# An audio tower on one core: layer 2 with its operands exchanged, and the edge between two groups in a new order

## The chip, the cores and the metric

One core of one Trainium2 chip runs one program. The metric is the device time of one execution in microseconds (us). Before the change it is 1043.96 us, the median of three runs (1043.05 to 1044.25).

## The reference, cut to what matters

Each of 64 sequences of 375 tokens with 256 features goes through two levels of a wavelet low-pass with stride 2 (99 tokens remain), then attention with 16 heads behind a layer norm, then a three-layer network with weights of +1 and -1 behind a second layer norm. Both have a residual.

```python
h = _L0_tok_ref(x, L0_tok_h0)
h = h + _L0_attn_ref(_layernorm(h), Wq, Wk, Wv, Wu, bu)
h = h + _L0_ffn_ref(_layernorm(h), k0, k1, k2, s0, s1, s2)
# _L0_ffn_ref
h = s0 * _conn_dense(k0, concatenate([x, -x]))   # 512 -> 1024
h = s1 * _conn_dense(k1, relu(h) * 2)            # 1024 -> 1024
h = s2 * _conn_dense(k2, relu(h) * 2)            # 1024 -> 256
```

## The kernel before

The sequences go in 16 groups of 4 (GB = 4); a group has 4 x 99 = 396 token columns (N). The program is written engine by engine: each of the five engine blocks has a function `group`, and every operation waits on counting semaphores by hand. Group numbers 2 to 13 are a hardware loop, the others are unrolled. There is no planner: the order of the calls in each block is the order on that engine, and each engine works strictly in that order.

What belongs to one call of `group(g)`: attention of group g, in four periods of one sequence each; the network of group f = g - 1, whose layer 1 (8 output tiles, cut into quarters of four matmuls by `fill`) fills those periods; the rows of group g + 1 (wavelet, norm, projections); and layer 2 of group f - 1 = g - 2. Ahead of the four periods lies the **edge**: the last sequence of the group before finishes its attention there (o_back, o_turn, project, y2_turn), layer 2 of group g - 2 fills the gaps, and then layer 0 of group f runs through (8 tiles of four matmuls, one every 396 columns).

All values of the network are split into a high and a low float16 part, so each product is made twice, and each tile that TensorE leaves in PSUM is read by ScalarE (the high part) and then by VectorE (the low part) before its bank is free.

The names that the change and the prediction touch:

- TensorE. `dwt` (L414, the wavelet as float32 matmuls), `y1_turn` (L420, transposes the normed row), `values` (L406), `scores` (L513) and `scores_T` (L533, L536), `attend` (L561), `o_back` (L569, four transposes of the attention's result, stationary 128x99, against the identity), `o_turn` (L420), `project` (L406), `y2_turn` (L420), `layer0` (L604), `layer1` (L620), `layer2` (L632). In `layer2` the activations a1h, a1l are stationary (128x99) and the weights w2 move (256 columns), so the output stands with tokens on the partitions: 4 sequences x 8 chunks x 2 parts.
- ScalarE. `oU_copy` (L948), `oT_copy` (oh, L962), `y2_high` (L968), `high0` and `high1` (L975, L981), `norm1` and `norm2` (L851, L858), `h_copy` (L845), `high_part` (kh, L937).
- VectorE. `norm_o` (rden L1293, o L1297), `o_lower` (ol, L1170), `residual` (h2, L1308), `stats1`, `center1`, `stats2`, `center2`, `top` (the row maximum, L1277), `y2_low` (L1327), `low` (L1333), `low_part` (ql, kl), `finish` (L1343, scales layer 2's result and adds the residual).
- GpSimd. `power1` and `power2` (the reciprocal root, L1523, L1528), `rope` (turned, roped, L1556, L1560), `add_bias` (L1534).
- SyncE. `store` and `keep_h2` wait for `finish`; behind them in its queue come the X loads and the h_tok rows of three sequences (`next_rows`), then the heads of qMh; `lay_heads` of qMl (8 DMAs) starts the group's queue and waits for q_low.

The last period of a group with a following one (`heads`) also makes the next group's q and k (`qk`) and the wavelet of the first sequence of the group after it; before the change it ends like this:

```python
fill(s, 6)
if heads:
    if ahead:
        pe.wait_ge(v_copied, n + GB)
        dwt(g + 2, 0)
    pe.wait_ge(h2_done, n)
    y2_turn(n - 1)
fill(s, 7)
attend(g, s, front, ahead, again)
```

Of the kernel before, what the change touches and what calls it, by code (L numbers as in the profile page):

```python
# [61 lines left out]
GB = 4  # L62
# [29 lines left out]
def build(nc, x, h0, Wq, Wk, Wv, Wu, bu, k0, k1, k2, s0, s1, s2, rope_cos, rope_sin, out):  # L92
    with ExitStack() as ctx:
# [82 lines left out]
        h2_prev = sb("h2_prev", [128, GB, D])  # L176
        st2 = sb("st2", [128, 6])
# [42 lines left out]
        l0_done, l1_done, l2_done = sem("l0_done"), sem("l1_done"), sem("l2_done")  # L220
        h_copied, y1T_copied, v_copied = sem("h_copied"), sem("y1T_copied"), sem("v_copied")
# [143 lines left out]
        def _(pe):  # L365
# [174 lines left out]
            def attend(g, s, front, ahead, again):  # L540
# [44 lines left out]
            def layer0(f, m, again, again_v, rows):  # L585
# [12 lines left out]
                elif m != 3 and again:  # L598

                    pe.wait_ge(fin_done, 2 * f - (m == 0))  # L600
# [24 lines left out]
            def layer2(f, b, c0=0, c1=C2):  # L625
                if b == 0 and c0 == 0:
                    pe.wait_ge(lo1, C2 * f + C2 - 1)
                for c in range(c0, c1):
                    if b == 0 and c == C2 - 1:
                        pe.wait_ge(lo1, C2 * f + C2)  # L630
                    for part in (a1h, a1l):
                        mm = pe.matmul(pF[b // 2][0:T, (b % 2) * D:(b % 2) * D + D], part[:, c, b * T:(b + 1) * T], w2[:, c, :],  # L632
                                       start=(c == 0 and part is a1h), stop=(c == C2 - 1 and part is a1l))
                if c1 == C2:
                    mm.then_inc(l2_done, 1)

            def group(g, attn, front, ahead, ffn):
# [3 lines left out]
                if later:  # L641
                    layer2(f - 1, 0, 0, 4)
# [25 lines left out]
                if later:  # L668
                    layer2(f - 1, 2, 4, C2)
# [54 lines left out]
                def period(s, heads):  # L724
# [19 lines left out]
                    fill(s, 3)  # L744
                    if s:
# [904 lines left out]
```

## Time and profile before

| | before |
|---|---|
| median of three runs | 1043.96 us |
| profiled execution | 1042.72 us |
| its span in the profile | 1040.8 us |
| TensorE busy (its weight loads) | 992.0 us (677.1 us) |
| VectorE, ScalarE, GpSimd busy | 677.7, 477.5, 248.4 us |
| mean granted clock of TensorE | 0.985 |
| DMA traffic | 60.22 MB |

A row of a timeline gives the start in us from the span's start, the length in us, engine, line, operation, what is written from what, shapes and count; in brackets the idle time of the engine before it and what ended it. Matmuls overlap: a matmul's length is its latency, and the distance from one start to the next is what it costs in a dense stream. The busy time of a group of rows counts overlapping rows once.

### The profile page before, as it was taken

What the parts mean: (1) busy time and instruction counts of PE and PEld (TensorE: products, weight loads), DVE (VectorE), ACT (ScalarE), POOL (GpSimd) and SP (SyncE); (2) the same over time, 40 slices, a digit from 0 to 9 for tenths busy, and PEclk for the clock granted to TensorE, in tenths of its full rate; (3) what the DMA queues carried; (4) which work ended last, traced back from release to release, by engine and by line L of the source; (5) the groups of instructions that cost most, each with busy time, mean ns of one, the idle gap of its engine ahead of it and who ended that gap; (6) DMA issues with size and microseconds to landing.
All of it is one profiled execution on the core that took longest, in us unless ns stands there. A gap on an engine that the chain in (4) does not pass through costs nothing.

```text
span 1040.8 us, 30433 instructions
## 1 busy us (share of the span) xinstructions
PE 992.0 (95%) x11152; PEld 677.1 (65%) x11152; DVE 677.7 (65%) x1617; ACT 477.5 (46%) x974; POOL 248.4 (24%) x343
## 2 busy tenths in 40 slices
PE   5787999999999999999999999999999999999998
PEld 2564676666766666676666667666666766667665
DVE  6766667666766766676666667666665766666642
ACT  2544445444454544445444544544445454444331
POOL 3324041311304032140403214140221314022000
PEclk9698999999999999999999999999999999999999
DMA  8321212131221203112120311312031130101010
GB/s 223 90 81 48 75 33 85 29 91 39 57 79 30 83 25 88 44 50 85 30 84 24 88 45 47 88 28 85 23 88 47 44 91 12 48 6 48 1 33 16
DMA packets 73228, 60.22 MB, mean 58 GB/s; under 512 B 13600, under 2 KB 73184, under 8 KB 73184
## 3 DMA queue, kind: packets, MB, share of 16 engines
q1 hardware_dynamic: 70784, 58.14, 19.7%
q10 hardware_dynamic: 2400, 1.49, 0.6%
q8 instruction: 28, 0.46, 0.2%
q14 instruction: 16, 0.13, 0.0%
HBM read 33.63 MB, written 6.49 MB: 39 GB/s over the span
## 4 chain that ended last, share of the span: by engine, by line
issue 60%; PE 18%; POOL 15%; DVE 3%; ACT 1%; POOLq 1%; DMA 0%; ACTq 0%; DVEq 0%
PE pF L620 7%; POOL turned L1556 5%; POOL h_bias L1534 4%; POOL roped L1560 3%; PE pF L632 2%; POOL rs L1528 2%; POOL rs L1523 2%; PE pF L604 1%; PE pM L406 1%; PE pM L420 1%; PE pO L561 1%; PE pO L406 1%; PE pA L533 1%; PE pM L569 1%; DVE mx L1277 1%
## 5 line engine op out<-in xcount | busy, mean ns | idle before, releaser
L620 PE MATMUL pF<-a0h,w 128*128 128x396 f16 x1024 | 339.5, 332 | 0.0
L620 PE MATMUL pF<-a0l,w 128*128 128x396 f16 x1024 | 337.3, 329 | 0.0
L620 PEld LDWEIGHTS pF<-a0h,w 128*128 128x128 f16 x1024 | 99.2, 97 | 74.6 <-issue 11.5
L1528 POOL TENSOR_TENSOR rs<-ve,half 99x1 f32<-99x1 f32 x64 | 35.1, 548 | 420.1 <-DVE ve L1317 420.1
L620 PEld LDWEIGHTS pF<-a0l,w 128*128 128x128 f16 x1024 | 99.8, 97 | 54.3
L955 ACT ACTIVATE ET<-pA,back 99x792 f32<-99x792 f32 x128 | 111.1, 917 | 26.9 <-PE pA L536 26.9
L1333 DVE SCALAR_TENSOR_TENSOR a1l<-pF,a1h 128x396 f16<-128x396 f32 x128 | 72.6, 567 | 71.5 <-ACT a1h L981 70.2
L632 PE MATMUL pF<-w,a1h 128*99 128x256 f16 x512 | 118.5, 275 | 0.0
L981 ACT ACTIVATE a1h<-pF 128x396 f16<-128x396 f32 x128 | 63.6, 497 | 118.5 <-PE pF L620 118.5
L632 PE MATMUL pF<-w,a1l 128*99 128x256 f16 x512 | 117.3, 273 | 0.0
L1277 DVE TENSOR_REDUCE mx<-pA 99x16 f32<-99x1584 f32 x64 | 115.1, 1799 | 1.2 <-PE pA L513 0.4
L1523 POOL TENSOR_TENSOR rs<-ve,half 128x1 f32<-128x1 f32 x64 | 35.6, 556 | 241.7 <-DVE ve L1179 241.7
L1556 POOL TENSOR_TENSOR turned<-turned,sinT 128x396 f32<-128x396 f32 x64 | 61.3, 957 | 84.4 <-DVE turned L1260 84.4
L632 PEld LDWEIGHTS pF<-w,a1h 128*99 128x99 f16 x512 | 64.1, 125 | 7.6 <-issue 5.8
L1308 DVE SCALAR_TENSOR_TENSOR h<-pM,back,h_bias 99x256 f32<-99x256 f32 x64 | 30.7, 480 | 57.6 <-PE pM L406 57.6
L858 ACT ACTIVATE y<-h,nb,rs 99x256 f32<-99x256 f32 x64 | 38.4, 600 | 64.6 <-DVE nb L1323 64.6
L1560 POOL TENSOR_TENSOR roped<-roped,turned 128x396 f32<-128x396 f32 x64 | 65.7, 1027 | 5.0
L632 PEld LDWEIGHTS pF<-w,a1l 128*99 128x99 f16 x512 | 64.2, 125 | 0.0
L875 ACT COPY V<-pO 99x256 f32<-99x256 f32 x58 | 21.6, 372 | 90.6 <-PE pO L406 87.5
L561 PE MATMUL pO<-ET,V 99*32 99x99 f32 x2048 | 57.4, 252 | 0.0
L561 PEld LDWEIGHTS pO<-ET,V 99*32 99x32 f32 x2048 | 43.3, 109 | 20.4 <-issue 20.2
L1534 POOL TENSOR_TENSOR h_bias<-h_tok,bu_b 99x256 f32<-99x256 f32 x64 | 47.4, 742 | 0.0
(191 smaller groups left out, 2031.7 us busy)
## 6 DMA issues: line engine op xcount, KB each, us to landing
X<-in_x_dram SPq DMA_DIRECT2D x128, 128.0 KB, 2.2
X<-in_x_dram SPq DMA_DIRECT2D x64, 112.0 KB, 2.0
h_prev<-h SPq DMA_DIRECT2D x64, 99.0 KB
out_dram<-ob SPq DMA_DIRECT2D x64, 99.0 KB
X<-in_x_dram SPq DMA_DIRECT2D x64, 96.0 KB, 2.1
h_tok<-h_blk SPq DMA_DIRECT2D x192, 25.0 KB
qMl<-ql SPq DMA_DIRECT2D x128, 24.8 KB, 1.9
qMh<-qh SPq DMA_DIRECT2D x124, 24.8 KB, 1.9
```

Of the source, the lines that this page charges most:

```text
L561: mm = pe.matmul(pO[32 * j:32 * j + 32, q * T:(q + 1) * T], V[0:T, s, q * QH + j, :], ET[0:T, PAIR * (q % 2) + j // PAIR, at:at + T], star ...
L620: mm = pe.matmul(pF[m % 2][:, 0:N], w1[:, c, m * 128:(m + 1) * 128], part[:, c, :], start=(c == 0 and part is a0h), stop=(c == C1 - 1 and ...
L632: mm = pe.matmul(pF[b // 2][0:T, (b % 2) * D:(b % 2) * D + D], part[:, c, b * T:(b + 1) * T], w2[:, c, :], start=(c == 0 and part is a1h), ...
L955: nc.scalar.activation(ET[0:T, half, :], pA[0:T, half, 0:BW], ACT.Exp, scale=back[0:T, 0:1]).then_inc(exp_done, 1)
L981: nc.scalar.activation(a1h[:, m, :], pF[m % 2][:, 0:N], ACT.Relu).then_inc(hi1, 1)
L1277: nc.vector.tensor_reduce(mx[0:T, :].rearrange("p (j i) -> p j i", j=RT)[:, :, 0:BH], pA[0:T, :, 0:BW].rearrange("p j (i t) -> p j i t", i ...
L1333: nc.vector.scalar_tensor_tensor(al[:, m, :], p[:, 0:N], 0.0, ah[:, m, :], ALU.max, ALU.subtract).then_inc(lo, 1)
L1523: nc.gpsimd.tensor_tensor(rs1[:, :], ve1[:, :], half[:, :], ALU.pow).then_inc(rstd1, 1)
L1528: nc.gpsimd.tensor_tensor(rs2[0:T, :], ve2[0:T, :], half[0:T, :], ALU.pow).then_inc(rstd2, 1)
L1534: nc.gpsimd.tensor_tensor(h_bias[0:T, s, :], h_tok[0:T, s, :], bu_b[0:T, :], ALU.add).then_inc(hb_done, 1)
L1556: nc.gpsimd.tensor_tensor(tv, tv, sinT[:, i % 2, :].unsqueeze(1).to_broadcast([128, GB, T]), ALU.mult).then_inc(sin_done, 1)
L1560: nc.gpsimd.tensor_tensor(roped[:, i, :], roped[:, i, :], turned[:, i, :], ALU.add).then_inc(rk_done if i < 2 else rq_done, 1)
```

## The change

Layer 2 exchanges its operands for all groups but the last: the weights w2 become stationary (128x128) and the 396 token columns of the activations move, for two tiles of output features. The output then stands with features on the partitions. ScalarE copies each tile into a new buffer zT, TensorE transposes it back (`z_turn`, two times four transposes) in the next call's first period, behind the fourth and the seventh quarter of layer 1, and `finish` reads the transposed result from bank pM there, not at the edge. Layer 0's third wait is now on the copies. The last quarter of layer 1's tile 7 leaves the last period and is made at the edge in two halves. The wavelet of the sequence ahead moves behind attend and y2_turn, into bank pF[0]; its statistics (stats1, center1) and norm1 move to the edge. At the edge, VectorE's, ScalarE's and GpSimd's orders change along. The condition that another group follows with attention and that layer 2 is due is called `held`.

The diff, cut to its core:

```diff
@@ TensorE @@
-                elif ahead:
+                elif ahead and not again:
                     pe.wait_ge(h_copied, n + GB + 2)
...
-                    pe.wait_ge(fin_done, 2 * f - (m == 0))
+                    pe.wait_ge(zT_copied, DC * f - (m == 0))
...
+            def layer2_T(f, r, c0, c1):
+
+                if r == 0 and c0 == 0:
+                    pe.wait_ge(lo1, C2 * f + C2 - 1)
+                for c in range(c0, c1):
+                    if r == 0 and c == C2 - 1:
+                        pe.wait_ge(lo1, C2 * f + C2)
+                    for part in (a1h, a1l):
+                        mm = pe.matmul(pF[r][:, 0:N], w2[:, c, r * 128:(r + 1) * 128], part[:, c, :],
+                                       start=(c == 0 and part is a1h), stop=(c == C2 - 1 and part is a1l))
+                if c1 == C2:
+                    mm.then_inc(l2_done, 1)
+
+            def z_turn(f, r):
+
+                if r == 0:
+                    pe.wait_ge(zT_copied, DC * (f + 1))
+                else:
+                    pe.wait_ge(fin_done, 2 * f + 1)
+                for b in range(2 * r, 2 * r + 2):
+                    for c in range(DC):
+                        at = (b % 2) * D + c * 128
+                        mm = pe.transpose(pM[0:T, at:at + 128], zT[:, c, b * T:(b + 1) * T], ident[:, :])
+                mm.then_inc(z_turned, 1)
...
-                if later:
-                    layer2(f - 1, 0, 0, 4)
+                held = later and attn
+                if later and not attn:
+                    layer2_T(f - 1, 0, 0, 2)
+                if held:
+                    layer1(f - 1, C2 - 1, C1 - 2, C1 - 1)
                 if ffn:
                     pe.wait_ge(y2_lo, GB * g - 1)
                     o_back(GB * g - 1)
-                if later:
-                    layer2(f - 1, 0, 4, C2)
+                if held:
+                    layer1(f - 1, C2 - 1, C1 - 1, C1)
+                    if front:
+                        pe.wait_ge(h_copied, GB * g + GB + 1)
+                    layer2_T(f - 1, 0, 0, 2)
+                elif later:
+                    layer2_T(f - 1, 0, 2, 4)
...
                 if ffn:
                     o_turn(GB * g - 1)
-                if attn and (later or not ffn):
+                if attn and later:
                     scores(g, 0)
-                if front:
-                    if ffn:
-                        pe.wait_ge(oU_copied, GB * g)
-                        y1_turn(GB * g + GB)
-                if later:
-                    layer2(f - 1, 1)
+                if front and ffn and not later:
+                    pe.wait_ge(oU_copied, GB * g)
+                    y1_turn(GB * g + GB)
+                if held:
+                    layer2_T(f - 1, 0, 2, 4)
+                elif later:
+                    layer2_T(f - 1, 0, 4, C2)
                 if ffn:
                     project(GB * g - 1)
-                if later:
-                    layer2(f - 1, 2, 0, 4)
+                if held and front:
+                    pe.wait_ge(oU_copied, GB * g)
+                    y1_turn(GB * g + GB)
+                if held:
+                    layer2_T(f - 1, 0, 4, C2)
+                    layer2_T(f - 1, 1, 0, 2)
...
-                if later:
-                    layer2(f - 1, 2, 4, C2)
+                if later and not attn:
+                    layer2_T(f - 1, 1, 0, 2)
+                if held:
+                    layer2_T(f - 1, 1, 2, 4)
...
-                if later:
-                    layer2(f - 1, 3, 0, 4)
+                if later and not attn:
+                    layer2_T(f - 1, 1, 2, 4)
                 if ffn:
                     y2_turn(GB * g - 1)
                 if later:
-                    layer2(f - 1, 3, 4, C2)
+                    layer2_T(f - 1, 1, 4 if held else 4, C2)
...
                     if s:
                         pe.wait_ge(y2_lo, n - 1)
+                        if s == 1 and later:
+                            pe.wait_ge(fin_done, 2 * f)
                         o_back(n - 1)
...
                     fill(s, 3)
+                    if s == 0 and later:
+                        z_turn(f - 1, 0)
...
                     fill(s, 6)
+                    if s == 0 and later:
+                        z_turn(f - 1, 1)
+                    if not heads:
+                        fill(s, 7)
+                    attend(g, s, front, ahead, again)
                     if heads:
-                        if ahead:
-                            pe.wait_ge(v_copied, n + GB)
-                            dwt(g + 2, 0)
                         pe.wait_ge(h2_done, n)
                         y2_turn(n - 1)
-                    fill(s, 7)
-                    attend(g, s, front, ahead, again)
+                    if heads and ahead:
+                        pe.wait_ge(turn_done, 4 * g + 8)
+                        dwt(g + 2, 0, pF[0])
@@ ScalarE @@
+            def zT_copy(f, r, again):
+                act.wait_ge(l2_done, DC * f + r + 1)
+                if again and r == 0:
+                    act.wait_ge(z_turned, 2 * f)
+                nc.scalar.copy(zT[:, r, :], pF[r][:, 0:N]).then_inc(zT_copied, 1)
...
                 if ffn:
                     oT_copy(GB * g - 1, True)
+                if attn and ffn and front and later:
+                    norm1(GB * g + GB, 0)
...
                     y1T_copy(GB * g + GB, 0, g + 1)
+                if ffn and later:
+                    zT_copy(f - 1, 0, not isinstance(g, int) or g >= 3)
...
                     y2_high(GB * g - 1, GB - 1, f, later)
+                if ffn and later:
+                    zT_copy(f - 1, 1, False)
...
-                    if heads and ahead:
-                        h_copy(n + GB + 1, 0, g + 2, True)
-                    if heads:
-                        y2_high(n - 1, s - 1, g, ffn)
-                    if ffn:
+                    if ffn and not heads:
                         high1(f, 2 * s + 1, later)
...
                     oU_copy(n, s or ffn)
+                    if heads:
+                        y2_high(n - 1, s - 1, g, ffn)
+                    if heads and ahead:
+                        h_copy(n + GB + 1, 0, g + 2, True, pF[0])
...
                         high_part(g + 1, 1, True)
-                        if ahead:
-                            norm1(n + GB + 1, 0)
+                        high1(f, C2 - 1, later)
@@ VectorE @@
                 if ffn:
                     norm_o(GB * g - 1, True)
-                if attn and (not isinstance(g, int) or g):
+                if held and front:
+                    dve.wait_ge(y1_done, GB * g + GB)
+                    stats1(GB * g + GB, 0)
+                if attn and (not isinstance(g, int) or g) and not held:
                     low_part(g, 2)
                     low_part(g, 3)
                 if ffn:
                     o_lower(GB * g - 1)
-                if attn and front and ffn:
+                if held and front:
+                    center1(GB * g + GB, True)
+                if held:
+                    low(pF[1], hi1, C2 * f, a1h, a1l, C2 - 1, lo1)
+                    low_part(g, 2)
+                if attn and front and ffn and not held:
                     y1_lower(GB * g + GB, 0)
-                if attn and ffn:
+                if attn and ffn and not held:
                     low_part(g, 0)
                 if ffn:
                     residual(GB * g - 1, GB - 1, f, later, True)
                     stats2(GB * g - 1, GB - 1)
-                if ffn and later:
-                    finish(f - 1, 0, not isinstance(g, int) or g >= 3)
+                if held and front:
+                    y1_lower(GB * g + GB, 0)
                 if ffn:
                     center2(GB * g - 1, True)
+                if held:
+                    low_part(g, 3)
+                    low_part(g, 0)
                 if attn and ffn:
                     top(GB * g)
                 if ffn:
                     y2_low(GB * g - 1, GB - 1)
-                if ffn and later:
-                    finish(f - 1, 1, not isinstance(g, int) or g >= 3)
...
+                    if s == 0 and ffn and later:
+                        finish(f - 1, 0, not isinstance(g, int) or g >= 3, pM)
...
+                    if s:
+                        center2(n - 1, s > 1 or ffn)
                     if heads:
                         rope(g + 1, 1, True, pF[0])
-                    if s:
-                        center2(n - 1, s > 1 or ffn)
...
+                    if s == 0 and ffn and later:
+                        finish(f - 1, 1, not isinstance(g, int) or g >= 3, pM)
+                    if ffn and not heads:
                         low(pF[1], hi1, C2 * f + 2 * s + 2, a1h, a1l, 2 * s + 1, lo1)
@@ GpSimd @@
-                    if s and front:
+                    if s and rows:
                         add_bias(n - 1 + GB, s - 1, g + 1, True)
                     if heads:
                         rope(g + 1, 0)
                         rope(g + 1, 1)
+                        add_bias(n - 1 + GB, s - 1, g + 1, True)
                         if ahead:
                             power1(n + GB + 1)
```

## Rows read from the trace of the kernel before

**Rows 1.** The page, part 1: TensorE's busy time, share of the span, instructions.
```profile
PE 992.0 (95%) x11152; PEld 677.1 (65%) x11152; DVE 677.7 (65%) x1617; ACT 477.5 (46%) x974; POOL 248.4 (24%) x343
```

**Rows 2.** Busy times of one group: length, PE, PEld, DVE, ACT, POOL, clock, DMA.
```profile
464.87:525.89 61.02, 60.11 (x692) 41.09 (x693) 40.86 (x99) 29.15 (x60) 14.97 (x20) 1.00 0.20 58
```

**Rows 3.** Timeline of TensorE: first layer 0 matmul of the second and thirteenth group.
```profile
159.72 0.34 PE L604 MATMUL pF<-y2h,w 128*128 128x396 f16 x1
...
830.98 0.34 PE L604 MATMUL pF<-y2h,w 128*128 128x396 f16 x1
```

**Rows 4.** Timeline of TensorE at one edge: start, length, instruction, [idle before it].
```profile
511.75 0.64 PE L414 MATMUL pO<-X,wavA 100*32 100x256 f32 x8
...
512.70 0.33 PE L620 MATMUL pF<-a0h,w 128*128 128x396 f16 x1
...
513.47 0.89 PE L561 MATMUL pO<-ET,V 99*32 99x99 f32 x32
514.28 0.31 PE L632 MATMUL pF<-w,a1h 128*99 128x256 f16 x1
...
515.20 0.60 PE L569 MATMUL pM<-ident,oU 128*99 128x128 f32 x4
515.63 0.27 PE L632 MATMUL pF<-w,a1h 128*99 128x256 f16 x1
...
517.26 0.39 PE L420 MATMUL pM<-ident,o 99*128 99x99 f32 x2 [0.59 <-DVE o L1297]
...
517.91 0.44 PE L420 MATMUL pO<-ident,y 128*128 128x128 f32 x2
518.18 0.27 PE L632 MATMUL pF<-w,a1h 128*99 128x256 f16 x1
...
519.93 0.27 PE L406 MATMUL pM<-wTh,oh 128*99 128x256 f16 x1
...
525.89 0.34 PE L604 MATMUL pF<-y2h,w 128*128 128x396 f16 x1
...
529.08 0.33 PE L604 MATMUL pF<-y2l,w 128*128 128x396 f16 x1
```

**Rows 5.** Timeline of VectorE at the same edge.
```profile
516.49 0.26 DVE L1293 RECIPROCAL rden<-pM 99x16 f32<-99x16 f32 x1 [0.37 <-issue]
516.78 0.42 DVE L1297 TENSOR_TENSOR o<-pM,rden 99x256 f32<-99x256 f32 x1
...
518.12 0.36 DVE L1170 TENSOR_TENSOR ol<-pM,oh 128x198 f16<-128x198 f32 x1
...
520.96 0.48 DVE L1308 SCALAR_TENSOR_TENSOR h<-pM,back,h_bias 99x256 f32<-99x256 f32 x1 [1.31 <-PE pM L406]
...
523.50 1.80 DVE L1277 TENSOR_REDUCE mx<-pA 99x16 f32<-99x1584 f32 x1
```

**Rows 6.** Timeline of ScalarE at the same edge.
```profile
514.42 0.49 ACT L948 COPY oU<-pO 128x396 f32<-128x396 f32 x1 [0.35 <-PE pO L561]
...
516.16 0.60 ACT L851 ACTIVATE y<-h_blk,nb,rs 128x256 f32<-128x256 f32 x1 [0.23 <-DVE nb L1185]
517.76 0.33 ACT L962 CAST oh<-pM 128x198 f16<-128x198 f32 x1 [1.00 <-PE pM L420]
```

**Rows 7.** Timeline of SyncE's queue at the same edge.
```profile
520.17 5.19 SPq L309 DMA_DIRECT2D qMl<-ql  x8
```

**Rows 8.** Timeline of GpSimd at the same edge.
```profile
514.35 1.02 POOL L1560 TENSOR_TENSOR roped<-roped,turned 128x396 f32<-128x396 f32 x1
515.32 0.55 POOL L1523 TENSOR_TENSOR rs<-ve,half 128x1 f32<-128x1 f32 x1
522.53 0.55 POOL L1528 TENSOR_TENSOR rs<-ve,half 99x1 f32<-99x1 f32 x1 [6.66 <-DVE ve L1317]
```

**Rows 9.** Timeline of TensorE at the last edge.
```profile
1001.76 0.39 PE L420 MATMUL pM<-ident,y 99*128 99x99 f32 x2 [0.56 <-ACT y L858]
```

**Rows 10.** Groups by line: count, busy us, mean ns of one, idle before.
```profile
L569 PE MATMUL pM<-ident,oU 128*99 128x128 f32 x256 | 39.5, 278 | 0.9 <-DVE y2l L1327 0.8
```

More of the change, by code:

```diff
@@ L176, in build @@
         h2_prev = sb("h2_prev", [128, GB, D])
+        zT = sb("zT", [128, DC, N])
         st2 = sb("st2", [128, 6])
@@ L623, in layer1, with layer2 @@
                     mm.then_inc(l1_done, 1)
-            def layer2(f, b, c0=0, c1=C2):
-                if b == 0 and c0 == 0:
+            def layer2_T(f, r, c0, c1):
+                if r == 0 and c0 == 0:
                     pe.wait_ge(lo1, C2 * f + C2 - 1)
                 for c in range(c0, c1):
+                    if r == 0 and c == C2 - 1:
[15 more added lines that the diff above has]
+                mm.then_inc(z_turned, 1)
+            def layer2(f, b):
+                if b == 0:
+                    pe.wait_ge(lo1, C2 * f + C2 - 1)
+                for c in range(C2):
                     if b == 0 and c == C2 - 1:
@@ L631, in layer2 @@
                     for part in (a1h, a1l):
[L632 to L635, printed above, removed]
+                        mm = pe.matmul(pF[b // 2][0:T, (b % 2) * D:(b % 2) * D + D], part[:, c, b * T:(b + 1) * T],
+                                       w2[:, c, :], start=(c == 0 and part is a1h), stop=(c == C2 - 1 and part is a1l))
+                mm.then_inc(l2_done, 1)
             def group(g, attn, front, ahead, ffn):
@@ L645, in group @@
                     o_back(GB * g - 1)
-                if later:
-                    layer2(f - 1, 0, 4, C2)
+                if held:
[5 more added lines that the diff above has]
+                    layer2_T(f - 1, 0, 2, 4)
+                if attn and not ffn:
+                    scores(g, 0)
                 if ffn:
                     o_turn(GB * g - 1)
-                if attn and (later or not ffn):
+                if attn and later:
                     scores(g, 0)
-                if front:
-                    if ffn:
-                        pe.wait_ge(oU_copied, GB * g)
-                        y1_turn(GB * g + GB)
-                if later:
-                    layer2(f - 1, 1)
+                if front and ffn and not later:
[5 more added lines that the diff above has]
+                    layer2_T(f - 1, 0, 4, C2)
                 if ffn:
                     project(GB * g - 1)
-                if later:
-                    layer2(f - 1, 2, 0, 4)
+                if held and front:
[4 more added lines that the diff above has]
+                    layer2_T(f - 1, 1, 0, 2)
                 if attn and ffn:
@@ L812, in group @@
                             fill(s, u)
+                            if s == 0 and u in (3, 6):
+                                z_turn(f - 1, u // 6)
                 if ffn and not attn:
@@ L1334, in low, with finish @@
                                                ALU.max, ALU.subtract).then_inc(lo, 1)
-            def finish(f, r, again):
+            def finish(f, r, again, p, last=False):
                 two = slice(2 * r, 2 * r + 2)
-                dve.wait_ge(l2_done, GB * f + 2 * r + 2)
+                if last:
+                    dve.wait_ge(l2_done, DC * f + 2 * r + 2)
+                else:
+                    dve.wait_ge(z_turned, 2 * f + r + 1)
                 for b in range(2 * r, 2 * r + 2):
@@ L1349, in group @@
                 later = not isinstance(g, int) or g >= 2
+                held = attn and later
                 if ffn:
                     norm_o(GB * g - 1, True)
-                if attn and (not isinstance(g, int) or g):
+                if held and front:
+                    dve.wait_ge(y1_done, GB * g + GB)
+                    stats1(GB * g + GB, 0)
+                if attn and (not isinstance(g, int) or g) and not held:
                     low_part(g, 2)
@@ L1441, in period @@
                         y2_low(n - 1, s - 1)
-                        if ahead:
-                            dve.wait_ge(y1_done, n + GB + 1)
-                            stats1(n + GB + 1, 0)
                     if s == 1 and isinstance(g, int) and g == 1:
                         ffn_weights(10)
-                    if ffn:
+                    if s == 0 and ffn and later:
+                        finish(f - 1, 1, not isinstance(g, int) or g >= 3, pM)
+                    if ffn and not heads:
                         low(pF[1], hi1, C2 * f + 2 * s + 2, a1h, a1l, 2 * s + 1, lo1)
-                    if heads and ahead:
-                        center1(n + GB + 1, True)
                     if s and not heads:
@@ L1480, in group @@
                         low(pF[0], hi1, C2 * f + 2 * s + 1, a1h, a1l, 2 * s, lo1)
+                        if s == 0:
+                            finish(f - 1, 0, True, pM)
+                            finish(f - 1, 1, True, pM)
                         low(pF[1], hi1, C2 * f + 2 * s + 2, a1h, a1l, 2 * s + 1, lo1)
@@ L1483, in group @@
                     for r in range(2):
-                        finish(f, r, later)
+                        finish(f, r, later, pF[r], True)
             groups(dve, front0, group)
```

5 lines of the change are left out of this document (3 added, 2 removed).

## The prediction, made before the changed kernel ran

> **What bounds the kernel now.** I read the page first. TensorE is busy for 95% of the span [rows 1], so the question is whether the other 5% lies in the stretch that the change touches. The busy times of one whole group, from the first layer 0 matmul of one group to that of the next, answer it: 60.11 of 61.02 us for TensorE, 40.86 for VectorE, 29.15 for ScalarE and 14.97 for GpSimd, at a granted clock of 1.00 [rows 2]. TensorE bounds the group; at most 0.91 us of it is idle. The period is the same all through the run: 11 groups lie between 159.72 and 830.98, 61.02 us each [rows 3]. So a saving in one group counts as often as the group occurs, and it has to come out of TensorE's own instructions or out of that 0.91.
>
> Where do matmuls of TensorE start? The timeline of one edge shows the cadences to count with. Layer 2's 16 matmuls of 256 columns start at 518.18 and project follows at 519.93: 0.109 us each. From 525.89 to 529.08 there are 19 steps of 396 columns: 0.168 each. The four transposes of o_back start at 515.20 and the next matmul at 515.63: 0.108 each [rows 4]. The same timeline shows one named wait, 0.59 us idle before o_turn (517.26) for VectorE's o. Counted from start to start it is 0.75 (the preceding matmul's slot ended at 516.51). Layer 0 waits too: VectorE's row maximum (top) runs from 523.50 for 1.80 us [rows 5], y2_low of 0.36 stands behind it, and layer 0 starts at 525.89 where its predecessor's slot ended at 525.61, 0.28 lost.
>
> **The change, part by part.**
> *Layer 2 turned.* Per group 64 matmuls of 256 columns (64 x 0.109 = 6.99) become 32 of 396 columns (32 x 0.168 = 5.36): 1.63 us less. Added are 8 transposes (z_turn) of the very form of o_back, 128x99 against a 128-wide identity: 8 x 0.108 = 0.87 us, all on the path, as they stand among period 0's layer 1. Net 0.76 per group.
>
> *New copies.* ScalarE gets two copies of 128x396 out of PSUM per group. The same size is oU's copy, 0.49 us [rows 6]; ScalarE is idle for half of the group [rows 2], so they cost nothing unless they hold back layer 0. The second copy starts when layer 2 ends, 0.2 + 0.49 us; its bank is written again by layer 0's third tile, after 8 x 0.168 = 1.34 us. Without that cover it would cost 0.7 per edge. The two finish steps leave the edge for period 0 with their lengths unchanged.
>
> *SyncE.* Behind finish hang, in queue order, store and keep_h2 of four samples, then X loads and h_tok rows of three samples. The four store and keep pairs go out some 8 us later than now. What they push back, h_tok, is wanted by add_bias one to two periods later, and a period is over 11 us ((61.02 - 14.14)/4, layer 0 included), and the X rows a group later, so I cost the eight and the 24 DMAs behind them at nothing. The 8 qMl DMAs (from 520.17, 5.19 us of issuing [rows 7]) wait for q_low, whose second half now stands behind center2. Counted from the last attend as below, center2 ends at 8.5 and that half at 9.1, the last issue at 14.3; scores_T, which waits for them, comes at 20.7 (layer 0 at 11.9, then 32 and 16 matmuls of 0.168 and 0.7 of turns), 6.4 us later, so this too is hidden.
>
> *The edge's order.* Count the new edge from the start of the last attend. It takes the slot right behind the sixth quarter of the period, where dwt starts now (511.75); from there to layer 0 the old edge takes 525.89 - 511.75 = 14.14 us [rows 4]. New, with TensorE's steps from the same rows:
> attend 0.81 (513.47 to 514.28), y2_turn and dwt 0.95 (511.75 to 512.70), two layer 1 matmuls 0.34: TensorE reaches o_back at 2.1. o_back needs y2_low: oU_copy starts 0.95 after attend (514.42) and lasts 0.49 [rows 6], y2_high is a 128x198 copy, 0.33 like oh, and y2_low 0.36 like ol [rows 5, 6]; with hand-overs of 0.05, and 0.1 of overlap on ScalarE, also 2.15. **No wait, but no slack.**
> o_back 0.43, layer 1 and layer 2 (6 x 0.168): TensorE at o_turn at 3.6. Norm_o: o_back's end 0.65 after its start, 0.29 between rden and o, o 0.42 [rows 5], hand-over 0.06: 3.6. The old 0.75 goes. The 0.37 "issue" before rden [rows 5], the turn of VectorE's loop, falls earlier, since low no longer stands between the maximum's chain and norm_o.
> o_turn and scores 0.65 (517.26 to 517.91), 4 matmuls 0.67: 4.9. o_low: oh 0.50 after o_turn, 0.33, then 0.36 and 0.1 [rows 5, 6]: 4.9 again. Project 0.66 (six of 0.109): 5.55.
> y1_turn **gets a new wait**. The next convolution moved here, so stats1 comes behind norm_o, at 3.45. Its chain: statistics to GpSimd's start 1.05 (that of stats2: 520.96 + 0.52 to 522.53), GpSimd's start to the end of norm1 1.44 (515.32 to 516.16 + 0.60) [rows 5, 6, 8], 0.06: 6.0. TensorE stands 0.45 us, and only matmuls that it could have done instead are queued behind it.
> y1_turn 0.27, 12 layer 2 matmuls 2.01, values 0.66, 4 matmuls 0.67, dwt 0.75, y2_turn 0.20, 8 matmuls 1.34: layer 0 at 11.9.
> Is y2_low there by then? Residual starts 1.03 after project (519.93 to 520.96), but behind low of tile 7 and low_part: 6.2. To GpSimd's start 1.57, rs 0.55, center2 0.25: 8.5; two low_parts at 0.55 each, 9.5; top 1.80, 11.3; y2_low 0.42: 11.75. **0.2 us to spare.** The old 0.28 goes.
>
> So the edge shrinks from 14.14 to 11.94: 2.20 us. The same by differences: 1.63 + 0.75 + 0.28 - 0.45 = 2.21.
>
> **The sum.** Thirteen edges (groups 2 to 14) gain 2.20: 28.6. Group 15's has no convolution and no y1 to lay over its chain, and group 16's only layer 2; the last edge waits for y already now (0.56, [rows 9]), so shorter layer 2 mostly becomes wait. Each lies between 0 and 2.2; I take 0. z_turn costs 15 x 0.87 = 13.1. Net 15.5 us less. The profiled execution took 1042.72 us (span 1040.8 and 1.9 around it), so it would become 1027.2; the median of the runs stands 1.24 higher, **1028.5**.
>
> What no row shows are the just-in-time meetings. At best all waits go, 13 x (1.63 + 1.03 - 0.87) - 1.7 = 21.5 saved, 1022.4. At worst each of the four meetings (o_back, o_turn, project, layer 0) misses by 0.15 to 0.2 us, about one hand-over and a half each: 0.65 per edge, 8.5 in all, 1037. I take the middle because each estimate rests on rows of the same instructions.
>
> **Rivals.**
> *A, the forecast, 0.74.*
> *B, the edge turns from work into latency, 0.16.* VectorE in order is the place: o_lower, center1, low, low_part, residual, statistics, y1_lower, center2, two low_parts, top and y2_low now form one column, and center1 waits in it for GpSimd, whose roped ended at 515.37 [rows 8] and which does add_bias ahead of the power. If scores or center1 finds GpSimd late, everything behind moves. One us per edge gives 1028.5 + 13 = 1041.5, between 1037 and 1044. For it: three meetings without slack. Against it: add_bias goes behind the two ropes, so these end earlier than now by its length.
> *C, slower: a transpose costs its length, 0.07.* The groups by line put a transpose of this form at 278 ns [rows 10]. If z_turn's eight ran one after the other at that price, beside matmuls that load other weights, they would cost 15 x 8 x 0.278 = 33.4 against 28.6 gained at the edges: 4.8 slower, 1048.8. It decides from 0.238 us each (28.6 / 120). Against it: 0.108 from start to start [rows 4].
> The Trainium skill says ("TensorE: Matmul & The Clock Gate", section "Part 4: PE-mode transpose") that a transpose takes about 275 ns within a kernel. By that the sum would be 33.0 - 28.6 = 4.4 us slower, 1048.4. This case's trace agrees with that as a length (278 ns) and not as a spacing (108).
> *D, all waits go, 0.03*: 1022.4.
>
> **How the numbers follow.** The runs of before spread over 1.2 us, so 0.2% (2.1 us) is about what can be told from no change. Faster: A, D and three quarters of B, 0.89; same: the rest of B, 0.04; slower: C, 0.07. The range goes from D's bound to A's worst, 1022 to 1037; B's upper part and C, some 0.2, are left out.
>
> **What would show it.** After: groups 59.7 us apart; 32 matmuls of 396 columns at layer 2's line, 0.168 apart; four transposes of zT in 0.43 us; no wait before o_turn; about 0.45 before y1_turn on ScalarE's y; layer 0 some 12 us after the last attend started. Wrong would be a wait of half a us or more at o_back, project, scores or layer 0 (B), transposes over 0.2 us apart (C), or TensorE waiting in the periods, above all at scores_T for qMl or at residual's users for h_tok.

## The result, and the profile after

The changed kernel takes 1025.77 us (median of 4 runs, 1025.06 to 1027.39) against 1043.51 for the kernel before beside it: ratio 0.9842, interval 0.9829 to 0.9854. Forecast was 1028.5 within 1022 to 1037. A second set of five runs gave 1026.0 against 1042.38, ratio 0.9841 (0.9827 to 0.9855).

The busy times of one group, of the changed kernel, answer to [rows 2]; the columns are the same.

```profile
454.58:514.27 59.69, 59.19 (x669) 38.34 (x668) 40.81 (x99) 29.79 (x62) 15.05 (x20) 1.00 0.21 59
```

The period is 59.69 us and not 61.02: 1.33 less in every group of the loop. TensorE is idle for 0.50 us of it where it was 0.91. VectorE's busy time has not changed, ScalarE's has grown by 0.64 with the two copies.

The timeline of TensorE at one edge answers to [rows 4]. It begins with the last attend.

```profile
502.18 0.89 PE L563 MATMUL pO<-ET,V 99*32 99x99 f32 x32
503.00 0.39 PE L422 MATMUL pM<-ident,y 99*128 99x99 f32 x2
503.32 0.64 PE L416 MATMUL pF<-X,wavA 100*32 100x256 f32 x8
503.89 0.34 PE L622 MATMUL pF<-a0h,w 128*128 128x396 f16 x1
...
504.32 0.68 PE L571 MATMUL pM<-ident,oU 128*99 128x128 f32 x4
504.84 0.33 PE L622 MATMUL pF<-a0h,w 128*128 128x396 f16 x1
...
505.17 0.33 PE L635 MATMUL pF<-a1h,w 128*128 128x396 f16 x1
...
505.90 0.39 PE L422 MATMUL pM<-ident,o 99*128 99x99 f32 x2
...
507.23 0.27 PE L408 MATMUL pM<-wTh,oh 128*99 128x256 f16 x1
...
508.46 0.41 PE L422 MATMUL pO<-ident,y 128*128 128x128 f32 x2 [0.41 <-ACT y L903]
...
512.70 0.39 PE L422 MATMUL pM<-ident,y 99*128 99x99 f32 x2
...
514.27 0.33 PE L606 MATMUL pF<-y2h,w 128*128 128x396 f16 x1
```

Layer 0 follows 12.09 us after the attend. The wait before o_turn (505.90) is gone from the list, one wait is new, the 0.41 before y1_turn (508.46). It is 0.41 in each edge from group 3 to 13. Counted as the prediction counts, from the end of project's last slot (507.89) to the start of y1_turn, it is 0.57. VectorE's rows at that edge, which answer to [rows 5], and one of ScalarE's show what stands just behind it: y2_low starts right behind the row maximum (done at 513.56) and ScalarE's y2_high (done at 513.60), and is done at 513.99, 0.28 before layer 0.

```profile
505.13 0.26 DVE L1356 RECIPROCAL rden<-pM 99x16 f32<-99x16 f32 x1 [0.86 <-PE pM L571]
...
511.76 1.80 DVE L1340 TENSOR_REDUCE mx<-pA 99x16 f32<-99x1584 f32 x1
513.63 0.36 DVE L1390 SCALAR_TENSOR_TENSOR y2l<-pM,y2h 128x198 f16<-128x198 f32 x1
```

```profile
513.26 0.34 ACT L1020 ACTIVATE y2h<-pM 128x198 f16<-128x198 f32 x1
```

rden now waits for TensorE's o_back and no longer behind "issue". The transposes of zT in period 0, on TensorE's timeline, answer to [rows 10]:

```profile
526.72 0.60 PE L649 MATMUL pM<-ident,zT 128*99 128x128 f32 x4
527.15 0.33 PE L622 MATMUL pF<-a0h,w 128*128 128x396 f16 x1
```

Four in 0.43 us. By their line they have a mean length of 272 ns, as o_back's have 278: a length that a dense stream doesn't pay.

Where did the time come from? From the first layer 0 to the end of the span the kernel before took 1040.8 - 96.90 = 943.9 us and this one 1023.3 - 95.01 = 928.3: 15.6 less. By steps: group 2 1.7, eleven groups of the loop 14.6, group 14 1.0, group 15 -0.2, group 16 -0.7, the rest of the program -0.9. The other 1.9 us of the span lie ahead of the first layer 0, where nothing was altered; the first experiment is about them.

### The profile page after: what moved, and what is told of

The parts are those of the page before. It is cut to its first block, busy times and chain, and to the rows that moved or that the text cites. A ratio compares the mean times of both kernels' runs of the same rounds, so it can differ in the third digit from the quotient of the medians.

```text
span 1023.3 us, 29807 instructions
## 1 busy us (share of the span) xinstructions
PE 975.8 (95%) x10792; PEld 634.0 (62%) x10792; DVE 676.4 (66%) x1617; ACT 487.4 (48%) x1004; POOL 249.6 (24%) x343
## 4 chain that ended last, share of the span: by engine, by line
issue 63%; POOL 17%; PE 14%; DVE 3%; ACT 1%; POOLq 1%; DMA 0%; ACTq 0%; DVEq 0%
PE pF L622 6%; POOL turned L1635 6%; POOL roped L1639 4%; POOL h_bias L1613 4%; POOL rs L1607 2%; POOL rs L1602 1%; PE pF L606 1%; PE pF L659 1%; PE pM L408 1%; DVE mx L1340 1%; PE pO L606 1%; PE pF L635 1%; PE pM L606 1%; PE pM L422 1%; PE pA L535 1%
## 5 line engine op out<-in xcount | busy, mean ns | idle before, releaser
L635 PE MATMUL pF<-a1h,w 128*128 128x396 f16 x240 | 79.5, 331 | 0.0
L635 PE MATMUL pF<-a1l,w 128*128 128x396 f16 x240 | 79.0, 329 | 0.0
L994 ACT ACTIVATE qh<-roped 128x396 f16<-128x396 f32 x32 | 17.0, 533 | 65.8 <-POOL roped L1639 65.8
L903 ACT ACTIVATE y<-h_blk,nb,rs 128x256 f32<-128x256 f32 x64 | 38.4, 601 | 19.9 <-DVE nb L1248 19.9
L1396 DVE SCALAR_TENSOR_TENSOR a0l<-pF,a0h 128x396 f16<-128x396 f32 x64 | 36.5, 571 | 15.3 <-ACT a0h L1027 12.1
```

The costliest lines, as they stand in the source:

```text
L635: mm = pe.matmul(pF[r][:, 0:N], w2[:, c, r * 128:(r + 1) * 128], part[:, c, :], start=(c == 0 and part is a1h), stop=(c == C2 - 1 and part ...
L1396: nc.vector.scalar_tensor_tensor(al[:, m, :], p[:, 0:N], 0.0, ah[:, m, :], ALU.max, ALU.subtract).then_inc(lo, 1)
```

## The experiments

All times are medians beside runs of the kernel before on the same chip. "Groups" is the distance from one first layer 0 matmul to the next in the loop: 61.02 before, 59.69 after.

**again: the changed kernel, no edit.**

> The changed kernel, unaltered. Edge theory: the groups step 59.69 us apart as in the first profile, and all that the groups and the last 40 us give is 15.6 us; the other 1.9 us by which its first profile is shorter lie ahead of the first layer 0 (95.01 against 96.90), where no instruction was altered, and come and go with the execution. So: 59.69 us per group again, the first layer 0 anywhere from 95 to 97.5, ratio to the kernel before 0.9830 to 0.9855. Rival: the start is really shorter, then the first layer 0 stands at 95.0 again.

Measured: 1026.0, ratio 0.9841; groups 59.69; the first layer 0 at 95.40, and 928.5 us from there to the end (928.3 in the first profile). Over the eleven profiles of changed kernels it stands from 95.01 to 97.52, with the same code up to there, so the start does vary. The busy times of the stretch from 50 to 80 us, with the granted clock in the third place from the end, go with it. First the kernel before (first layer 0 at 96.90), then the changed one (95.01), then turns_twice (below, 97.52):

```profile
50.00:80.00 30.00, 24.55 (x365) 18.47 (x360) 19.60 (x48) 15.29 (x29) 6.54 (x11) 0.90 0.27 81
```

```profile
50.00:80.00 30.00, 24.00 (x377) 18.11 (x374) 21.16 (x52) 16.14 (x30) 8.35 (x13) 0.99 0.26 78
```

```profile
50.00:80.00 30.00, 25.14 (x369) 19.45 (x362) 19.96 (x48) 15.57 (x30) 6.76 (x11) 0.87 0.28 80
```

Where the granted clock is below 1.00, part of these 30 us passed at the lower of the two levels (1.2 GHz): in the profile of before the 396-column matmuls stand 0.33 apart at 73.1 to 73.7 us, in that of after 0.167; in that of turns_twice the low part lies earlier (granted 0.61 from 50 to 60 us, 1.00 from 70 to 80). TensorE is busy for 24 to 25 of the 30 us, in short bursts with waits between them. So single executions differ by about 2 us in a part that no change here touches, and group steps tell more than one total.

**turn_only: layer 2 turned, no new order.**

```diff
-                    layer2(f - 1, 0, 0, 4)
+                    layer2_T(f - 1, 0, 0, 2)
...
+                    if s == 0 and later:
+                        z_turn(f - 1, 0)
```

(and so on for the other pieces, with zT's copies and finish as in the changed kernel)

> The kernel before with layer 2 turned, copied, transposed back in period 0 and finished there, and nothing else: the convolution, the last quarter of tile 7 and the orders of the edge stay. Edge theory (the edge is a chain of hand-overs, and work saved there only shows if the order lets it): less layer 2 leaves o_turn waiting longer and layer 0 waiting for y2_low, which comes at 11.5 instead of 12.4 us after the last attend; the edge gains 0.9 and the transposes take 0.87 back: 0 to 3 us faster than before, 1041 to 1044, groups 60.8 to 61.1 apart. Work theory (TensorE's work sets the time): 0.76 us per group, 11 us faster, 1032.5, groups 60.26 apart.

Measured: 1041.47 against 1042.38, ratio 0.9987 (0.9976 to 0.9999); groups 60.93. **The turn alone brings 0.09 us per group**, not the 0.76 that TensorE's work shrinks by. Two lines of TensorE's timeline at an edge show where most of the rest went, two of VectorE's why:

```profile
575.97 0.39 PE L422 MATMUL pM<-ident,o 99*128 99x99 f32 x2 [0.89 <-DVE o L1341]
...
583.77 0.34 PE L606 MATMUL pF<-y2h,w 128*128 128x396 f16 x1 [0.38 <-DVE y2l L1371]
```

```profile
574.61 0.21 DVE L1229 TENSOR_SCALAR nb<-mv,rs 128x1 f32<-128x1 f32 x1 [0.91 <-POOL rs L1574]
575.20 0.26 DVE L1337 RECIPROCAL rden<-pM 99x16 f32<-99x16 f32 x1 [0.37 <-issue]
```

o_turn's wait grew from 0.59 to 0.89 and layer 0 now stands idle 0.38 for y2_low (counted from the end of the last slot, as the prediction counts, 0.54 where 0.28 was lost before). VectorE sat in center1 for GpSimd's power (0.91), and norm_o could only follow.

**center_late: turn_only, and center1 behind norm_o.**

```diff
-                    if heads and ahead:
-                        center1(n + GB + 1, True)
...
                 if ffn:
                     norm_o(GB * g - 1, True)
+                if attn and front and ffn and later:
+                    center1(GB * g + GB, True)
```

> The kernel of turn_only with one VectorE instruction moved: center1 of the convolution's row, which waits for GpSimd, goes from the last place of the period to behind norm_o at the edge. If what held o_turn in the old order was this wait in VectorE's queue (rden stood 0.8 us behind the end of o_back, with center1 and the loop's turn in front of it): rden starts at o_back's end, o_turn 0.74 earlier, y1_turn then waits 0.1 for y, layer 0 0.6 earlier; groups 60.3 apart instead of 60.93, 7 to 8 us faster than turn_only, 1033 to 1035. If the matmuls' order alone makes the edge's length: no change against turn_only, 1041.5.

Measured: 1035.44, ratio 0.9927 (0.9911 to 0.9944); groups 60.37, 0.56 less than turn_only. The total is 0.4 above the range that stood there, the groups are as expected. One VectorE instruction of 0.2 us, moved, brings 0.56 us per group where the 0.76 us of TensorE's work taken out had brought 0.09 by itself, since norm_o no longer queues behind a wait for GpSimd. What the same move brings to the kernel before, without the turned layer 2, was not tried. VectorE's and TensorE's timelines:

```profile
572.36 0.26 DVE L1337 RECIPROCAL rden<-pM 99x16 f32<-99x16 f32 x1 [0.84 <-PE pM L571]
```

```profile
573.13 0.39 PE L422 MATMUL pM<-ident,o 99*128 99x99 f32 x2 [0.23 <-DVE o L1341]
```

**quarter_kept: the last quarter of tile 7 stays in the period.**

```diff
-                if held:
-                    layer1(f - 1, C2 - 1, C1 - 2, C1 - 1)
...
-                    layer1(f - 1, C2 - 1, C1 - 1, C1)
...
-                    if not heads:
-                        fill(s, 7)
+                    fill(s, 7)
```

> The changed kernel, but with the last quarter of layer 1's tile 7 made in the last period, ahead of the attend, as before. Edge theory: the two halves of the quarter cover y2_low's and norm_o's hand-overs; without them o_back waits 0.35 us and o_turn another 0.3, 0.6 to 0.7 per edge over 14 edges: 1033 to 1036, groups 60.3 apart. Work theory: the same matmuls in another place, no change, 1025.8.

Measured: 1035.59, ratio 0.9926 (0.991 to 0.9942); groups 60.37: 0.68 longer for the same matmuls in another place. TensorE's timeline:

```profile
569.34 0.89 PE L563 MATMUL pO<-ET,V 99*32 99x99 f32 x32
...
571.48 0.68 PE L571 MATMUL pM<-ident,oU 128*99 128x128 f32 x4 [0.36 <-DVE y2l L1386]
...
573.05 0.39 PE L422 MATMUL pM<-ident,o 99*128 99x99 f32 x2 [0.23 <-DVE o L1356]
...
575.61 0.41 PE L422 MATMUL pO<-ident,y 128*128 128x128 f32 x2 [0.41 <-ACT y L899]
...
581.43 0.33 PE L606 MATMUL pF<-y2h,w 128*128 128x396 f16 x1
```

The two halves of 0.34 us each cover one hand-over each: o_back's for y2_low (0.36) and o_turn's for o (0.23). The edge itself, from the attend (569.34) to layer 0 (581.43), takes 12.09 us as in the changed kernel, with 0.67 us of matmuls less in it, and y1_turn starts 6.27 us after the attend (6.28 there): up to y1_turn its length is set by the hand-overs, and the quarter fills time that would else be wait.

**turns_twice: each transpose of z_turn made twice.**

```diff
-                for b in range(2 * r, 2 * r + 2):
+                for b in 2 * list(range(2 * r, 2 * r + 2)):
```

> The changed kernel with each of z_turn's transposes made twice (16 instead of 8 per group). If a transpose costs its spacing of 0.108 us: 15 x 0.87 = 13 us more, 1038.8, groups 60.55 apart. If it costs its length of 0.278 us: 33 us more, 1059. If z_turn stands where TensorE would wait anyway: no change.

Measured: 1039.39, ratio 0.9964 (0.9951 to 0.9977); groups 60.57, 0.88 more for 8 more transposes: 0.11 each. TensorE's timeline in period 0:

```profile
596.14 1.03 PE L649 MATMUL pM<-ident,zT 128*99 128x128 f32 x8
597.01 0.33 PE L622 MATMUL pF<-a0h,w 128*128 128x396 f16 x1
```

Eight in 0.87 us. Rival C is out.

**bias_first: GpSimd's add_bias ahead of the last two ropes again.**

```diff
-                    if s and rows:
+                    if s and front:
                         add_bias(n - 1 + GB, s - 1, g + 1, True)
...
-                        add_bias(n - 1 + GB, s - 1, g + 1, True)
                         if ahead:
                             power1(n + GB + 1)
```

> The changed kernel with GpSimd's add_bias ahead of the last two ropes in the last period, as before: roped comes 0.73 us later. Edge theory: scores waits 0.26 and project 0.33 longer, but y1_turn's wait of 0.41 behind them takes that up, and low of tile 7 comes 0.1 later: 0 to 0.15 per edge, 0 to 2 us slower than the changed kernel, groups 59.7 to 59.85 apart. Rival B (a late GpSimd moves everything behind it): 0.7 per edge, 9 us slower, groups 60.4 apart.

Measured: 1026.01, ratio 0.9832 (0.9809 to 0.9855), groups 59.69: no change. TensorE's timeline shows the slack being used up:

```profile
567.38 0.40 PE L515 MATMUL pA<-kh,qMh 32*99 32x99 f16 x16 [0.18 <-ACT kh L989]
...
569.37 0.41 PE L422 MATMUL pO<-ident,y 128*128 128x128 f32 x2 [0.16 <-ACT y L903]
```

scores waits 0.18 for k, and y1_turn's wait falls from 0.41 to 0.16. A late GpSimd does reach TensorE, as rival B said, but the wait for y behind it takes it up. In this order, this part of the change earns nothing; whether it does where the wait for y is gone (stats_early, below) was not tried.

**y1_late: y1_turn behind the second half of layer 2's first tile.**

```diff
-                if held and front:
-                    pe.wait_ge(oU_copied, GB * g)
-                    y1_turn(GB * g + GB)
                 if held:
                     layer2_T(f - 1, 0, 4, C2)
-                    layer2_T(f - 1, 1, 0, 2)
+                if held and front:
+                    pe.wait_ge(oU_copied, GB * g)
+                    y1_turn(GB * g + GB)
+                if held:
+                    layer2_T(f - 1, 1, 0, 3)
```

> The changed kernel with y1_turn behind the second half of layer 2's first tile instead of ahead of it (the pieces of the second tile then are 3, 2 and 3 chunks). Edge theory: TensorE's wait of 0.41 for y goes, but y2_low still comes 11.85 us after the last attend, since VectorE's column does not hang on y1_turn; layer 0 moves only from 12.09 to about 11.9: 0.2 per edge, 2 to 3 us in all, groups 59.5 apart, a new wait of about 0.2 ahead of layer 0. Work theory (each idle time of TensorE counts by itself): 0.41 x 13 = 5.3 us, groups 59.28 apart.

Measured: 1025.53, ratio 0.9831 (0.9813 to 0.9848); groups 59.47, 0.22 less. The totals can't tell that from the changed kernel, the groups can. The wait for y is gone and layer 0 stands behind y2_low instead: TensorE's last matmul before it starts 0.37 earlier, where the cadence is 0.168, so 0.20 is wait; y2_low, done at 573.60, needs 0.15 to reach TensorE. Another 0.12 is lost ahead of values, which now stands behind y1's low part (done at 570.16). Of the 0.57 taken out at y1_turn these two leave about 0.25; the step shows 0.22.

```profile
569.99 0.33 PE L635 MATMUL pF<-a1l,w 128*128 128x396 f16 x1
570.28 0.31 PE L408 MATMUL pO<-wTh,y1h 128*99 128x256 f16 x1
...
573.38 0.33 PE L635 MATMUL pF<-a1l,w 128*128 128x396 f16 x1
573.75 0.34 PE L606 MATMUL pF<-y2h,w 128*128 128x396 f16 x1
```

```profile
569.79 0.37 DVE L1228 TENSOR_TENSOR y1l<-pO,y1h 128x200 f16<-128x200 f32 x1
...
573.24 0.36 DVE L1391 SCALAR_TENSOR_TENSOR y2l<-pM,y2h 128x198 f16<-128x198 f32 x1
```

**late_lows: y1_late, and two low_parts behind y2_low.**

```diff
-                if held:
-                    low_part(g, 3)
-                    low_part(g, 0)
                 if attn and ffn:
                     top(GB * g)
                 if ffn:
                     y2_low(GB * g - 1, GB - 1)
+                if held:
+                    low_part(g, 3)
+                    low_part(g, 0)
```

> The same as y1_late, and VectorE's two low_parts (second half of q, first half of k) go behind y2_low, so that the row maximum starts 1.0 us earlier. Edge theory: y2_low then hangs on y2_turn and y2_high, 11.7 after the last attend, and layer 0 follows at 11.7 to 11.75: 0.35 to 0.4 per edge, 4.5 to 5.3 us faster than the changed kernel, groups 59.3 apart; q_low comes 2.4 us later and SyncE's qMl with it, but scores_T has 6 us to spare. Rival (low_parts are needed early): a wait at scores_T for qMl of up to 2 us per group.

Measured: 1025.34, ratio 0.9823 (0.9803 to 0.9843); groups 59.70. Neither side of this expectation came about: there is no gain (edge theory), and no wait at scores_T (rival). VectorE's timeline shows that the maximum was not the last thing that y2_low waited for:

```profile
572.97 1.80 DVE L1341 TENSOR_REDUCE mx<-pA 99x16 f32<-99x1584 f32 x1
575.74 0.36 DVE L1391 SCALAR_TENSOR_TENSOR y2l<-pM,y2h 128x198 f16<-128x198 f32 x1 [0.97 <-ACT y2h L1021]
```

It ended 0.97 us before y2_low began, which waited for y2_high: y2_low is done 11.70 after the attend, as in y1_late (11.71), and layer 0 comes at 11.85 (11.86). So the maximum and y2_high were both just in time there, and moving one alone gives nothing. What the low_parts cost behind y2_low shows in layer 0: VectorE comes late to low of its first tiles, and the sixth tile starts 579.84 - 576.25 = 3.59 us after the first, in y1_late 577.11 - 573.75 = 3.36. That is the 0.23 by which the groups are longer.

**stats_early: the moved statistics interleaved with norm_o.**

```diff
+            def norm_o_stats1(n, m, s):
...
+                nc.vector.bn_stats(st1[:, :], h_blk[:, s, :]).then_inc(stat1, 1)
+                dve.wait_ge(oU_turned, n + 1)
...
+                nc.vector.reciprocal(rden[0:T, :], ov[:, :, HD]).then_inc(rden_done, 1)
+                wait_apart(dve, stat1, m + 1)
+                nc.vector.bn_aggr(mv1[:, :], st1[:, :]).then_inc(aggr1, 1)
...
-                if ffn:
-                    o_lower(GB * g - 1)
                 if held and front:
                     center1(GB * g + GB, True)
+                if ffn:
+                    o_lower(GB * g - 1)
```

> The changed kernel with the statistics of the moved convolution interleaved with norm_o on VectorE (bn_stats ahead of the reciprocal, where VectorE stands idle 0.86 us for o_back; the aggregate between reciprocal and product; center1 ahead of o_lower). Edge theory: y is done before project ends, the wait of 0.41 goes, low of tile 7 and residual move up by 0.2, so y2_low too: layer 0 at 11.66 to 11.75, 0.35 to 0.4 per edge, 4.5 to 5.5 us faster than the changed kernel, groups 59.3 apart. Rival: the inserted instructions delay o by 0.2 and o_turn waits instead; then no change.

Measured: 1020.14, ratio 0.9783 (0.9761 to 0.9804); groups 59.20, 0.49 less than the changed kernel. VectorE's timeline shows the interleaving, TensorE's no wait left at the edge:

```profile
561.87 0.43 DVE L1234 BATCH_NORM_STATS2 st<-h_blk 128x6 f32<-128x256 f32 x1 [0.30 <-ACT h_blk L897]
562.43 0.26 DVE L1237 RECIPROCAL rden<-pM 99x16 f32<-99x16 f32 x1
562.60 0.12 DVE L1239 BATCH_NORM_AGGREGATE mv<-st 128x2 f32<-128x6 f32 x1
562.72 0.42 DVE L1242 TENSOR_TENSOR o<-pM,rden 99x256 f32<-99x256 f32 x1
```

```profile
559.48 0.89 PE L563 MATMUL pO<-ET,V 99*32 99x99 f32 x32
...
565.19 0.38 PE L422 MATMUL pO<-ident,y 128*128 128x128 f32 x2
...
570.89 0.33 PE L635 MATMUL pF<-a1l,w 128*128 128x396 f16 x1
571.08 0.34 PE L606 MATMUL pF<-y2h,w 128*128 128x396 f16 x1
```

Here nearly the whole wait for y arrives (0.49 of the 0.57 counted from the slot), unlike in y1_late. y1_turn starts 5.71 after the attend and not 6.28, and layer 0 at 11.60 and not 12.09. What y2_low waits for moved along on both sides: residual and the row maximum start 0.2 earlier after the attend, y2_high, behind TensorE's own earlier order, 0.52.

**stats_again: the same kernel in more rounds.**

> The kernel of stats_early, unaltered, in more rounds, as the version that beats both: groups 59.20 apart, 0.49 us per group faster than the changed kernel; ratio to the kernel before 0.977 to 0.980, and the first layer 0 again anywhere from 95 to 97.5.

Measured: 1021.52, ratio 0.9791 (0.9776 to 0.9806); groups 59.19 to 59.21; the first layer 0 at 96.83. It is faster than both kernels, by 2.1% against the one before (whether by more than 2% its interval leaves open), and its interval lies clear of the changed kernel's.

## Why the prediction was right, step by step

**The bound and the period.** TensorE bounds the group, and groups were to stand 59.7 us apart; they stand 59.69 apart.

**The edge's order.** The meetings came out as worked out: o_back 2.14 after the attend (2.15), o_turn 3.72 (3.6), project 5.05 (4.9), y1_turn 6.28 (6.0), y2_low done 11.81 (11.75), layer 0 12.09 (11.94). The edge gave 14.14 - 12.09 = 2.05 and not 2.20. (The terms of the text add up to 11.90; 11.94 is what its 2.20 leaves of 14.14.) The step that was a little off is the new wait. It was taken as 0.45 from the end of project's slots; counted so it is 0.57, and the 0.41 of the row counts from the end of the last matmul's latency. y1_turn comes 0.28 later than the sum had it: by 0.13 because VectorE's statistics start at 3.58 and not 3.45, by 0.07 from GpSimd's start to the end of norm1 (1.51 and not 1.44) and by 0.09 in the hand-over to TensorE (0.15 and not 0.06). As project was 0.15 late too, the wait itself is longer by 0.12. At layer 0 the text had y2_low alone behind the row maximum; y2_high is as late (513.60), and of the 0.28 between y2_low and layer 0 the hand-over needs 0.15.

**What the sum left out.** Layer 0's sixth tile started 3.44 us after its first and now starts at 3.35; and z_turn's first half fills 0.06 of a gap ahead of scores_T (0.16 before, 0.10 after). With a hundredth of cadence that makes 0.16 per group: 2.05 - 0.88 + 0.16 = 1.33, the measured step. These are two errors of opposite sign. So are those outside the loop: the steps of groups 2 and 14 gave 1.7 and 1.0 where the sum has 2.20 and 1.33, and those of groups 15 and 16 gave 0.7 and 0.2 more than it has. That 15.5 was forecast and 15.6 measured from the first layer 0 on is in part luck.

**z_turn.** 8 x 0.108 forecast, 0.88 per group by turns_twice. The trace agrees with the Trainium skill ("TensorE: Matmul & The Clock Gate", section "Part 4: PE-mode transpose") on the length only (272 ns here, for a float32 form where the page has bf16); by that length the change would have been slower.

**SyncE.** The stores go out from 524.91, 10.6 us after layer 0's start, where they went out 0.2 ahead of it (525.67 against 525.89 [rows 4]): nearer 11 us later than the 8 of the text, and TensorE still waits for nothing behind them. qMl is issued from 511.39, 9.2 after the attend (9.1 in the text). SyncE's queue before, then after:

```profile
525.67 0.37 SPq L303 DMA_DIRECT2D out_dram<-ob  x1
```

```profile
511.39 5.18 SPq L311 DMA_DIRECT2D qMl<-ql  x8
524.91 0.36 SPq L305 DMA_DIRECT2D out_dram<-ob  x1
```

**Groups 15 and 16.** Taken as no gain, with z_turn to pay: -0.2 and -0.7 by steps, -0.9 in the rest. In group 15 TensorE met waits that the prediction did not price, among them o_back for y2_low and scores for the heads of q on SyncE's queue:

```profile
922.05 0.68 PE L571 MATMUL pM<-ident,oU 128*99 128x128 f32 x4 [0.59 <-DVE y2l L1390]
...
923.58 0.35 PE L422 MATMUL pM<-ident,o 99*128 99x99 f32 x2
924.56 0.40 PE L515 MATMUL pA<-kh,qMh 32*99 32x99 f16 x16 [0.63 <-DMA qMh<-qh]
```

Without a convolution between attend and o_back TensorE is ready earlier, but o_back starts 2.13 us after the attend (919.92), as in the loop (2.14), and scores would have come at about 4.0 in both. What differs is the last of the eight qMh DMAs: issued 1.8 us after the attend in both, it landed 2.7 us after its issue here and 1.9 in the loop. Why it took longer is open; in the second profile of the same kernel the wait is 0.84.

**The 2.7 us by which the median lies under the forecast.** Of these 1.9 are the difference between the starts of two single profiled executions (96.90 and 95.01), which the sum took over as if they were equal, and 0.1 is the rest of the profile. The other 0.65 come from the step to the median, 1.24 above the profiled execution before and 0.59 after. The range did not hold this spread, though it is larger than most of the meetings that it did hold.

**The rivals.** B did not come about, but quarter_kept shows how near it lay: without the quarter's cover o_back and o_turn wait at once, 0.68 per group, and the edge is no shorter (12.09 us in both). GpSimd was not its trigger (bias_first). C is out by turns_twice. D, all waits gone, was put at 1022.4; stats_early, where they are gone, takes 1020.1 and 1021.5.

**Which part earns what.** Taken in this order, the difference of 1.33 per group goes in three steps: turn alone 0.09 (turn_only), center1 out of norm_o's way 0.56 (center_late), and 0.68 for all the rest, as much as keeping the quarter gives back (quarter_kept). In another order the shares may differ. So the text's difference sum, "1.63 + 0.75 + 0.28 - 0.45", is right as a sum and misleading as a list of causes: layer 2's 1.63 only arrives because the order gives the hand-overs other cover. What the new order, or center1's move alone, would gain without the turn was not tried. Nor was the convolution's move undone by itself, since its copy, statistics and norm move with it on three engines.

## What to carry to other kernels

At a seam where every engine hands over to another, matmuls taken out become wait unless the order gives each hand-over other work to hide behind; count the meetings one by one, by start times, before counting work. An in-order engine that waits for a slow neighbour with a small instruction (center1 for GpSimd) holds back everything queued behind it, and moving that one instruction can bring more (0.56 here) than the work saved had brought by itself (0.09). A wait is worth its length only if nothing else ends right behind it: the 0.57 us (0.41 of them idle in the row) gave 0.22 when only TensorE's order was changed, and 0.49 when the late chain itself came earlier.

## What the runs showed that was not expected

The program's first 95 us vary by up to 2.5 us (first layer 0 at 95.01 to 97.52) with identical instructions, along with TensorE's granted clock from 50 to 80 us: 0.98 or 0.99 in the three executions that got there by 95.4 us, 0.95 and 0.96 in the two at about 96, and 0.87 to 0.92 in the seven from 96.4 on. Why the clock fell in one execution and not in another is open. From the first layer 0 on, the changed kernel repeated to 0.2 us (928.3 and 928.5) and stats_early to 0.4 (922.3 and 922.7).
